# The second chunk's route weights spread over the partitions by TensorE instead of by DMA

**Profile.** The page is one execution under the profiler, slowest core; times in us unless marked ns, Lnnn a source line. Parts: engine busy times, 40 slices in busy tenths (PEclk is TensorE's granted clock), DMA queues, the critical chain, the costliest instruction groups (busy, mean ns, idle before and its releaser), DMA issues.

```text
span 169.1 us, 2732 instructions; the slowest of 8 cores (165.8 to 169.1 us)
## 1 busy us (share of the span) xinstructions
PE 137.9 (82%) x970; PEld 95.5 (56%) x970; DVE 136.8 (81%) x241; ACT 98.9 (58%) x185; POOL 70.6 (42%) x53
## 2 busy tenths in 40 slices
PE   5997987475798668767969999999997889799880
PEld 2344562032234334333739768877786869799770
DVE  5089699957799999997999999999964499299932
ACT  3087689088969995357485924434550397856300
POOL 1081000519999999991062633507111130014211
PEclk9999999655559996955585999999999999999898
DMA  5600018999400000000000000000000001700101
GB/s 123 181 3 0 0 29 191 233 329 356 171 2 4 0 0 4 0 0 0 0 0 6 0 0 0 4 0 0 0 2 4 0 2 21 225 10 0 31 4 31
DMA packets 4268, 8.30 MB, mean 49 GB/s; under 512 B 589, under 2 KB 2718, under 8 KB 4126
## 3 DMA queue, kind: packets, MB, share of 16 engines
q1 hardware_dynamic: 4110, 8.08, 16.6%
q10 hardware_dynamic: 144, 0.05, 0.1%
HBM read 6.54 MB, written 0.27 MB: 40 GB/s over the span
## 4 chain that ended last, share of the span: by engine, by line
DVE 45%; PE 19%; issue 17%; ACT 5%; POOL 5%; DMA 4%; DVEq 2%; POOLq 0%
DVE h L737 18%; DVE B L723 8%; POOL ef L352 4%; DMA weight<-route_scratch 3%; PE bank L912 3%; PE bank L996 3%; DVE weight L646 3%; DVE hc L747 2%; PE A L1137 2%; DVE ef L707 2%; DVE hidden_lo L842 2%; DVE hidden_hi L845 2%; PE bank L1037 2%; ACT ef L486 1%; PE bank L1048 1%
## 5 line engine op out<-in xcount | busy, mean ns | idle before, releaser
L737 DVE TENSOR_TENSOR_SCAN h<-abar,carry,B 128x256 f32<-128x256 f32 x60 | 39.9, 728 | 3.6 <-ACT carry L513 3.2
L352 POOL TENSOR_TENSOR ef<-ef,u_w 128x1024 f32<-128x1024 f32 x14 | 32.6, 2390 | 21.7 <-ACT ef L486 21.7
L996 PE MATMUL bank<-hc,fold 128*64 128x256 f32 x128 | 20.8, 453 | 4.6 <-DVE hc L747 4.4
L747 DVE TENSOR_TENSOR hc<-h,A 128x1024 f32<-128x1024 f32 x16 | 19.5, 1221 | 1.6 <-PE A L1003 1.2
L723 DVE TENSOR_TENSOR B<-u_both,A 128x1024 f32<-128x1024 f32 x16 | 19.6, 1222 | 0.0
L496 ACT ACTIVATE abar<-dt_both,a_neg 128x1024 f32<-128x1024 f32 x15 | 16.9, 1144 | 2.3 <-DVE h L737 2.3
L1077 PE MATMUL C<-x1t_hi,w_lo 128*128 128x256 f32 x48 | 15.3, 318 | 0.6 <-DVE hidden_lo L847 0.3
L486 ACT ACTIVATE ef<-C,a_neg 128x1024 f32<-128x1024 f32 x14 | 15.6, 1121 | 0.0
L996 PEld LDWEIGHTS bank<-hc,fold 128*64 128x64 f32 x128 | 9.1, 158 | 10.5 <-DVE hc L747 4.6
L1078 PE MATMUL C<-x1t_hi,w_hi 128*128 128x256 f32 x48 | 14.2, 296 | 0.0
L1081 PE MATMUL C<-x1t_lo,w_hi 128*128 128x256 f32 x48 | 14.2, 296 | 0.0
(11 more groups left out here) (207 smaller groups left out, 326.1 us busy)
## 6 DMA issues: line engine op xcount, KB each, us to landing
hidden<-in_w SPq DMA_DIRECT2D x4, 512.0 KB, 6.0
w<-in_w SPq DMA_DIRECT2D x1, 2048.0 KB, 13.2
weight<-route_scratch SPq DMA_DIRECT2D x4, 256.0 KB, 6.5
dt_both<-h SPq DMA_DIRECT2D x6, 128.0 KB, 2.4
x_sb<-in_x_t SPq DMA_DIRECT2D x2, 256.0 KB, 4.8
u_both<-u_both SPq DMA_DIRECT2D x4, 128.0 KB, 4.9
mats<-in_mats SPq DMA_DIRECT2D x1, 384.0 KB, 6.9
w_in<-in_w_in SPq DMA_DIRECT2D x2, 128.0 KB, 4.5
```

The source lines that it names most:

```text
L352: pool.tensor_tensor(ef[s % EF_RING][:], ef[s % EF_RING][:], u_w[:], ALU.mult).then_inc(f_pool, 1)
L737: ins = dve.tensor_tensor_scan(h[n % RING][:, g], abar_of[n][:, g], drive[:, g], carry[c][:, k, g:g + 1], ALU.mult, ALU.add)
L747: dve.tensor_tensor(hc[n % RING][:], h[n % RING][:], over_groups(c_rows), ALU.mult).then_inc(hc_done, 1)
L996: ins = pe.matmul(ysum_bank[q * Q:(q + 1) * Q, i * TC:(i + 1) * TC], fold[:], hc[n % RING][:, g, :], start=False, stop=(n % NP == NP - 1 a ...
```

**Old kernel.**

| | us |
|---|---|
| time, median of 3 runs | 170.57 (170.47 to 170.57) |
| the profiled execution's own time | 170.87 |
| its span on core 0, the slowest | 169.1 |
| spans of cores 0 to 7 | 169.1, 166.8, 166.4, 168.9, 167.8, 165.8, 168.5, 167.8 |
| mean granted TensorE clock, cores 0 and 3 | 0.869 and 0.843 |
| core 0 busy: TensorE, VectorE, ScalarE, GpSimd | 137.9, 136.8, 98.9, 70.6 |

**Task.**

```python
scores = xf @ Wr + br
_, top_idx = jax.lax.top_k(scores, K)                      # K = 2 of E = 8
mask = jax.nn.one_hot(top_idx, E, dtype=scores.dtype).sum(-2) > 0
router_weights = jax.nn.softmax(jnp.where(mask, scores, -jnp.inf), axis=-1)
h = jax.nn.gelu(jnp.einsum('td,edp->etp', xf, W1) + b1[:, None, :])   # D = 128, P = 512
y = jnp.einsum('etp,epd->etd', h, W2) + b2[:, None, :]
out = jnp.einsum('te,etd->td', router_weights, y)
```

**Change tried.** In the second chunk the transposed route weights stand on 40 partitions: on partitions 0 to 7 and, the same again, on 32 to 39. ScalarE copies them with rounding, and VectorE overwrites partitions 32 to 39 with the weights less their rounded part. For each pair of experts TensorE multiplies this tile with a zero-one selection, one product of 256 columns for each expert, into bank 6, and ScalarE copies the 512 columns into the `weight` tile that `weigh` reads. GpSimd makes the selection once, earlier, and clears `route`. The store to DRAM and the four loads are gone. `b2_rows` moves into another buffer. All of the diff, with one line of context:

```diff
@@ -66,6 +66,8 @@
     ROUTER_STEPS = 17
+    REST_AT = 32
+    ROUTE_ROWS = REST_AT + NE
@@ -123,11 +125,12 @@
         vareps2, rstd2 = sb("vareps2", [P, NT]), sb("rstd2", [P, NT])
-        score, top8, above, equal, rank, chosen, escore, emask, route = (
-            sb(n, [P, NT, NE]) for n in ("score", "top8", "above", "equal", "rank", "chosen", "escore", "emask", "route"))
+        score, top8, above, equal, rank, chosen, escore, emask = (
+            sb(n, [P, NT, NE]) for n in ("score", "top8", "above", "equal", "rank", "chosen", "escore", "emask"))
+        route = sb("route", [P, NT, ROUTE_ROWS])
         n_above, room, esum, einv, below, e_below = (
             sb(n, [P, NT]) for n in ("n_above", "room", "esum", "einv", "below", "e_below"))
-        route_rows, b2_rows = sb("route_rows", [NE, TC]), sb("b2_rows", [NE, DM])
+        route_rows = sb("route_rows", [NE, TC])
         weight = sb("weight", [P, NE, TC])
@@ -150,6 +153,9 @@
         WIDE = DH * HALF
+        b2_rows = total[1][0:NE, 0:DM]
+        route_pick = hidden_hi_room[0:ROUTE_ROWS, EXPERTS_HELD, :].rearrange("p (e m) -> p e m", e=NE)
+        route_split = hidden_hi_room[0:ROUTE_ROWS, EXPERTS_HELD + 1, 0:TC]
         xs_w = weight_flat[:, 0:WIDE].rearrange("p (h t) -> p h t", h=DH)
@@ -193,10 +199,10 @@
         score_bank = [(banks[7], banks[0])[c][:, TC:TC + NT * NE] for c in range(CHUNKS)]
-        route_bank = [(banks[1], banks[0])[c][0:NE, 0:TC] for c in range(CHUNKS)]
+        route_bank = [(banks[1], banks[0])[c][0:ROUTE_ROWS, 0:TC] for c in range(CHUNKS)]
+        weight_bank = banks[6].rearrange("p (e t) -> p e t", e=2)
         sum_bank = banks[0][:, 0:TC]
         bias_bank = banks[1][:, TC:2 * TC]
-        route_dram = nc.dram_tensor("route_scratch", (NE, TC), F32, kind="Internal").ap()
@@ -229,8 +235,9 @@
             sem("score_ready"), sem("router_step"), sem("router_exp"), sem("route_turned"), sem("route_copied"))
-        route_stored = sem("route_stored")
-        weight_loaded = [sem(f"weight_loaded{i}") for i in range(4)]
+        route_cleared, route_pick_set, route_rounded, route_split_done = (
+            sem("route_cleared"), sem("route_pick_set"), sem("route_rounded"), sem("route_split_done"))
+        weight_spread, weight_copied = sem("weight_spread"), sem("weight_copied")
         w1_hi_done, w1_split = sem("w1_hi_done"), sem("w1_split")
@@ -281,7 +288,7 @@
             sp.dma_start(wdt[:], wdt_in).then_inc(wdt_loaded, 16)
-            sp.dma_start(b2_rows[:], b2_in).then_inc(b2_loaded, 16)
+            sp.dma_start(b2_rows, b2_in).then_inc(b2_loaded, 16)
             def cross_dt(c):
@@ -305,12 +312,6 @@
-            sp.wait_ge(route_copied, CHUNKS)
-            sp.dma_start(route_dram, route_rows[:]).then_inc(route_stored, 16)
-            sp.wait_ge(route_stored, 16)
-            for k in range(4):
-                sp.dma_start(weight[:, 2 * k:2 * k + 2, :],
-                             route_dram[2 * k:2 * k + 2].partition_broadcast(P)).then_inc(weight_loaded[k], 16)
             sp.wait_ge(ln2_done, 1)
@@ -328,6 +329,7 @@
             pool.memset(b_warm[:], 0.0).then_inc(b_warm_cleared, 1)
+            pool.memset(route[:], 0.0).then_inc(route_cleared, 1)
@@ -384,6 +386,16 @@
                 pool.tensor_tensor(w2_lo[k], w2[:, 2 * k:2 * k + 2], w2_hi[k].bitcast(F32), ALU.subtract).then_inc(w2_split[k], 1)
+
+            def route_picks():
+
+                def over_columns(rows):
+                    return rows.unsqueeze(2).to_broadcast([ROUTE_ROWS, NE, P])
+
+                one_hot = slice(0, ROUTE_ROWS)
+                pool.wait_ge(scan_done, PAIRS - EXPERTS_HELD)
+                pool.tensor_tensor(route_pick, over_columns(ident[one_hot, 0:NE]), over_columns(ident[one_hot, REST_AT:ROUTE_ROWS]),
+                                   ALU.add).then_inc(route_pick_set, 1)
@@ -402,6 +414,7 @@
             rest_of_w2(1)
+            route_picks()
             add_term(5)
@@ -558,7 +571,10 @@
                 act.wait_ge(route_turned, c + 1)
-                act.copy(route_rows[:], route_bank[c]).then_inc(route_copied, 1)
+                if c > 0:
+                    act.copy(route_split, route_bank[c]).then_inc(route_rounded, 1)
+                    return
+                act.copy(route_rows[:], route_bank[c][0:NE]).then_inc(route_copied, 1)
@@ -575,6 +591,11 @@
                 ins.then_inc(term_weighed, 1)
+
+            def weights_of_pair(k):
+
+                act.wait_ge(weight_spread, k + 1)
+                act.copy(weight[:, 2 * k:2 * k + 2, :], weight_bank).then_inc(weight_copied, 1)
@@ -602,6 +623,8 @@
                         act.copy(half_of(hidden_hi, e, 0), late_half(e, 0)).then_inc(hidden_hi_act, 1)
+                    if c > 0 and j == 1 and FFN_AHEAD - 1 <= e < FFN_AHEAD - 1 + NE // 2:
+                        weights_of_pair(e - FFN_AHEAD + 1)
@@ -824,12 +847,23 @@
                     dve.wait_ge(term_weighed, TERMS)
-                dve.tensor_tensor(route[:], emask[:], over_experts(einv[:]), ALU.mult).then_inc(router_step, 1)
+                if c == 0:
+                    dve.wait_ge(route_cleared, 1)
+                if c > 0:
+                    dve.tensor_tensor(route[:, :, REST_AT:], emask[:], over_experts(einv[:]), ALU.mult)
+                dve.tensor_tensor(route[:, :, 0:NE], emask[:], over_experts(einv[:]), ALU.mult).then_inc(router_step, 1)
+
+            def rest_of_route():
+
+                rest = slice(REST_AT, ROUTE_ROWS)
+                dve.wait_ge(route_rounded, 1)
+                dve.tensor_tensor(route_split[rest, :], route_bank[1][rest], route_split[rest, :].bitcast(F32),
+                                  ALU.subtract).then_inc(route_split_done, 1)
                 dve.wait_ge(y_ready, NE + e + 1)
-                dve.wait_ge(weight_loaded[e // 2], 16)
+                dve.wait_ge(weight_copied, e // 2 + 1)
                 if e > 0:
@@ -892,6 +926,8 @@
                 split_hidden(e)
+                if e == 0:
+                    rest_of_route()
             for e in range(NE):
@@ -1110,6 +1146,18 @@
+            def spread_weights(k):
+
+                if k == 0:
+                    pe.wait_ge(route_pick_set, 1)
+                    pe.wait_ge(route_split_done, 1)
+                    pe.wait_ge(gated, CHUNKS)
+                else:
+                    pe.wait_ge(weight_copied, k)
+                for i in range(2):
+                    ins = pe.matmul(weight_bank[:, i], route_pick[:, 2 * k + i, :], route_split, start=(i == 0), stop=(i == 1))
+                ins.then_inc(weight_spread, 1)
+
             def second_layer(c, e):
@@ -1121,6 +1169,8 @@
                 if c > 0:
+                    if e < NE // 2:
+                        spread_weights(e)
                     pe.wait_ge(w2_split[e // 2], 1)
@@ -1144,7 +1194,7 @@
                     w = slice(t * P, (t + 1) * P)
-                    ins = pe.matmul(bias_bank[:, w], route_rows[:, w], b2_rows[:], start=(t == 0), stop=(t == NT - 1))
+                    ins = pe.matmul(bias_bank[:, w], route_rows[:, w], b2_rows, start=(t == 0), stop=(t == NT - 1))
                 ins.then_inc(bias_ready, 1)
```

**Forecast.** TensorE was taken to bound core 3, the slowest core after: 170.57 us, plus 0.8 (products 1.0 less 0.2 from small waits), less 0.2 for its shorter span, gives 171.2 us; 8 times in 10 between 169.6 and 172.2.

**After the run.** Slower: a run takes 1.2% more time than it did.

The changed kernel takes 172.76 us (median of 5 runs, 172.53 to 172.92) where the kernel before took 170.57 us beside it. The ratio is 1.0116, with a 95% interval from 1.0075 to 1.0158: the change costs about 2 us. The forecast was 171.2 us, 0.6 us slower than before, and its range ended at 172.2 us.

A forecast was written before the change was run, and what follows sets the result against it.

The forecast's parts named there:

- the price of the products: Second layers of experts 0 to 3, TensorE: eight added products 0.12 us apart cost 1.0 us, 1.1 us where half run at 0.81.
- 0.2 us between cores 0 and 3: Core 3's span before the change is 0.2 us shorter than core 0's, so 0.2 us is subtracted from the forecast.
- The granted clock: Second chunk, TensorE: denser work might bring the lower clock earlier, as on core 3 (0.81), and core 0's gain would be gone.
- 0.2 us where the 0.82 us stand: Core 3, end of the stage: small waits there give back 0.2 us of the about 1.0 us that the products add.
- The step that TensorE bounds the stage on the late core: Core 3, second chunk: TensorE is the limit and doesn't stop for the DMA, so about 1.0 us is added, less 0.2 us.
- TensorE's 1.05 us and perhaps 1 us more: Core 0: TensorE gets back its 1.05 us and pays 1.0 us; VectorE's slack behind it is worth perhaps 1 us.
- the strongest way to the other side: Cores like core 0 at full clock set the time; a third of the 3.42 us stall returns, 169.4 us; faster: chance 0.32.
- The slowest cores after are of the late kind: Whole kernel: the slowest core after the change becomes core 3, at 171.2 us.
- The step on VectorE's first weighing: Core 0, second chunk: with the DMA wait gone, VectorE could weigh about 2.9 us earlier.
- The step on ScalarE: Second chunk, ScalarE: the four added copies of 512 columns fit into ScalarE's waits.

**Why the prediction had the direction right and the size wrong.**

The main cause: spreading the second chunk's weights by TensorE costs TensorE 2.5 us in the stage in which it is the limit, while the DMA wait that it removes cost less than that: at most 0.9 us, the lower clock included, on the late core of the profile before, and 2.2 us on the core with the longest wait. The cores that set the time after are late ones: their scans end late, after a longer time at a granted clock of 0.50, and they start the experts of the second chunk over 1 us after the others. The stretch from the router's maximum to the last layer norm's statistics takes 27.62 us in the changed kernel and 25.15 us in the same kernel without the eight products. In the kernel before, with the DMA only moved ahead of the stage, it takes 25.09 us. The times agree: without the products, the one execution that had no core at a granted clock of 0.81 took 170.27 us, 0.3 us under the 170.57 us before and 2.5 us under the 172.76 us after. It is one execution, and beside it the kernel before took 170.70 us or more.

The step that failed is the price of the products. It was put as "consecutive products start 0.12 us apart at full clock, so eight are 1.0 us, and 1.1 us where half of them run at 0.81". They cost 2.5 us. Only 1.0 us of that is products: doing each twice, in the same form, added 1.0 us to the stretch. The other 1.5 us is the change of form. The products read 40 partitions between products that read 128, and the four steps around a pair take 0.21 or 0.22 us each instead of 0.12. With zeros added to make them 128 partitions tall, and their number and the copies left as they were, the 1.5 us were gone (26.12 us for the stretch); with sixteen full-height products it was 27.08 us, shorter than with eight of 40 rows. The forecast took the spacing from rows in which every product had the same form, and no such row tells what a different one costs. The Trainium skill's TensorEngine Tiling (Array Packing), section Key Properties, says that changing the tiling mode, and not just the tile, drains TensorE. The runs agree in kind, with 0.38 us for one passage there and back, if a product of 40 rows counts as another mode; that, and whether a drain is what happens inside, the trace doesn't show.

Had the term been 2.5 us instead of 1.0 us, the forecast would have been 172.7 us, within 0.1 us of the time measured. Part of that closeness is luck. The two profiled executions, from which the clock account below is taken, lie only 1.66 us apart (170.87 and 172.53 us), the medians 2.19 us; and the forecast started from the median of 170.57 us, but took its 0.2 us between cores 0 and 3 from the execution of 170.87 us.

The granted clock was thought to stay as it was on the late cores, or to fall sooner. It did neither. Before, core 3, a late one, had 0.81 from about 149 to 159 us; after, no core fell below 1.00 in the stage. Before, its products stood 0.13 us apart at 0.81 instead of 0.12. Its timeline, kernel before:

```profile
150.47 0.30 PE L1078 MATMUL B<-x1t_hi,w_hi 128*128 128x256 f32 x1
150.60 0.30 PE L1081 MATMUL B<-x1t_lo,w_hi 128*128 128x256 f32 x1
150.73 0.30 PE L1077 MATMUL A<-hidden_hi,w_lo_early 128*128 128x256 f32 x1
150.87 0.30 PE L1078 MATMUL A<-hidden_hi,w_hi 128*128 128x256 f32 x1
```

With the DMA ahead of time and the clock at 1.00 the stretch was 25.09 us, against 25.97 us on this core before, in which TensorE never stopped for the DMA; so nearly all of these 0.88 us are the clock. Cores held at 0.81 for the whole stretch bear that out: with full-height products they needed 28.56 us against 26.12 us, 0.085 us more for each us, and core 3 before was at 0.81 for about 10.5 us. Its account is then: 25.97 us, less 0.82 us for the clock and the little that the wait took, plus 2.47 us for the products, 27.62 us, where 27.61 us were measured. The forecast had 0.2 us where the 0.82 us stand. Why the clock stayed up was not tried: the changed kernel's pauses are one candidate, but sixteen full-height products, with fewer pauses, kept it up as well, and so did the denser kernels on the cores that were not held at 0.81 throughout.

The step that TensorE bounds the stage on the late core was right. The wait of 3.42 us on core 0 looked like the prize; core 3, with nearly the same span, waited only 1.37 us, and TensorE was never idle behind it. With the DMA issued some 40 us earlier the stretch came down from 27.30 us on core 0 and 25.97 us on core 3 to 25.1 us on every core at full clock. The forecast gave core 0 back TensorE's 1.05 us and perhaps 1 us more, and it was 2.2 us. Of the wait only about 1.3 us is slack: on three cores at full clock before, waits of 2.40, 2.50 and 2.98 us made the stretch 1.1, 1.2 and 1.7 us longer. So the strongest way to the other side, that a third of the 3.42 us comes back and the time is 169.4 us, asked for too little on such a core, and it failed by the products' price. The slowest cores after are of the late kind, as forecast: cores 0 and 2 with 170.7 us, core 3 with 170.6 us.

The step on VectorE's first weighing was right: the first weighing comes 7.33 us into the stretch on core 3, and 10.20 us on core 0 before, 2.87 us later; 2.9 us had been forecast. The step on ScalarE was right too: its four copies of 0.61 us leave the stretch at 25.15 us, against 25.09 us in the kernel that has neither copies nor products. VectorE's waits for rounded hidden tiles after the change, 2.6 us in four places, look like a fault of the copies, and are not: with the products gone and the copies there, one such wait of 0.43 us is left, and the stretch is as short as without either. They are TensorE's lateness, handed on through ScalarE.

**What to carry to other kernels.**

Price a new TensorE product between others by its form as well as its columns: a product of 40 rows between products of 128 cost 0.31 us here, and with zeros below it 0.12 us. Where TensorE is busy without a gap, moving work to it to remove another engine's wait pays only if that wait, less the slack behind it, is longer than the products on the very core that sets the time. Here the slack was about 1.3 us and the products 2.5 us, and the wait was anything from 0.80 to 3.42 us. So look at every core near the largest span and not only at the one that the page shows. And look at the whole stage: on two cores before, TensorE did not stop right behind the waits of 2.40 and 2.50 us, only at two places over 10 us later, and the stage was still 1.1 and 1.2 us longer.

**What the runs showed of the hardware.**

The passage from products of 128 rows to products of 40 rows and back cost 0.38 us: with two short products it made four steps of 0.21 to 0.22 us where 0.12 us is usual. The 0.38 us did not depend on whether two or four short products stood between. The same four DMAs took different times on different cores: on core 0, with four other cores issuing theirs within 0.4 us, the first weighing came 5.9 us after the issue, and on core 3, which issued 1.3 us later than core 0, 3.8 us after. But on core 1, one of those four, it came 3.7 us after, so crowding alone does not explain the difference, and no run tested it. TensorE's granted clock has a third reading beside 0.50 and 1.00, namely 0.81. It came in the last stage on cores 0 to 3 before. In the profiled executions of three other kernels it was the highest clock of a pair of neighbouring cores from about 50 us on, while the two other cores of the same die went their usual way up to 1.00: with the selection at full height and eight products such a pair took 175.1 and 172.6 us. Cores with the mean clock of such a pair (0.73 to 0.78) came in 13 of 14 executions of the three kernels without the 40-row form and without doubled products, in 3 of 14 of the kernel before beside the experiments, and in none of the 13 of the changed kernel and the two with doubled products, of which the one with sixteen full-height products ran on another chip. Its cause stays open.
